# Two blocks' gathers and weighted sums placed among the turns of the loop over expert groups

## Chip, cores and metric

The kernel runs on one core of a Trainium2 chip. The metric is the time of one execution on the device in microseconds (us). A profiled execution has a span (first to last instruction of the core) and its own time, which is a little longer. Engines are named as the profile names them: PE is TensorE, DVE is VectorE, ACT is ScalarE, POOL is GpSimd, SP is SyncE, whose queue issues the plain and the transposing DMAs.

## The reference, cut to what matters

An activation x of 16 sequences x 256 tokens x 128 channels passes six residual stages: a mixture of experts, an attention, the same mixture of experts again, a dense feed-forward stage, a windowed attention, and the dense stage again. Each stage works on a layer norm of x.

```python
x = x + 0.5 * _L0_ffn_ref(_layernorm(x), router_w, expert_bias, w_gate, w_down, w_gate_shared, w_down_shared)
x = x + _L0_attn_ref(_layernorm(x), qkv_w, qkv_b, out_w, out_b, decay_alpha)      # 16 heads of 8, decay over distance
x = x + 0.5 * _L0_ffn_ref(_layernorm(x), ...)                                     # the same weights
x = x + 0.5 * _L1_ffn_ref(_layernorm(x), W1, b1, W2, b2, scale)                   # 128 -> 512 -> 128, gelu
x = x + _L1_attn_ref(_layernorm(x), Wq, bq, Wk, bk, Wv, bv, Wo, bo)               # windows of 32 keys
x = x + 0.5 * _L1_ffn_ref(_layernorm(x), ...)

# the mixture of experts: 160 experts, 8 of them for each token
probs = sigmoid(x @ router_w.T + expert_bias)
top_w, top_idx = top_k(probs, 8)                      # weights divided by their sum, times 2.5
h1 = silu(einsum('th,eih->eti', x, w_gate))           # 128 -> 64 in each expert
routed = einsum('eti,ehi->th', h1 * weight, w_down)   # 64 -> 128, summed over the token's 8 experts
```

## The kernel before, in words

The 4096 tokens form 8 blocks of 512, and a block 4 tiles of 128 tokens. The kernel has two layers, each with three parts.

Routing (`route`, `scatter`): for each block the router picks 8 experts for each token and gives each of the 8 copies a slot in a DRAM array `xg`, which is cut into tiles of 128 slots. A tile belongs to one expert. Tiles are given out in the order of the blocks, so a block's slots lie in the first 160 + 32 x (block + 1) tiles. GpSimd scatters the token rows there with indirect DMAs, 8 for each tile of tokens. For layer 1 this part runs among the attention of layer 0.

Loop over expert groups (`experts`, lines 439, 603, 995 and 1322): the 416 tiles are taken in 104 groups of 4. A turn has a part on each engine. SP loads group i with a transposing DMA (line 449), which may run 6 groups ahead (it waits for `hid_full`, the gate matmuls of group i - 6), and behind load i it issues the store of group i - 14 to the DRAM array `yg` (line 453). PE does the gate matmuls of group i (627, 629), the transposes of group i - 3 (641), high halves and then low halves, and the down matmuls of group i - 5 (654). DVE reduces the gate sums of group i (1332), copies low halves of group i - 4 (1359), forms the gated product of group i - 1 (1342) and the low halves of group i - 2 (1350). ACT makes high halves (1010), copies them (1018), copies the result of group i - 6 out of PSUM (1025) and computes tanh (1003). Buffers between the engines are double; the store buffers are five.

Behind the loop, gather and combine: for each tile of tokens GpSimd reads the 8 result rows of each token with 8 indirect DMAs (`gather`, line 521) into one of two buffers `yk`, and DVE sums them with their weights into x (`combine`, lines 1383 to 1392: nine instructions). Gather waits once for the stores of all 104 groups and then, for each tile, until the tile two before it has been summed.

Attention (`proj`, `attention`, `out`; in layer 1 also `ffn` before and after): block by block. `proj` normalizes a block (DVE 1180 to 1195, ACT 964, PE 545), and projects it with pairs of matmuls (685, 691) of which ACT takes the two halves (1050, 1064). Attention takes the 32 head and sequence units of a block two at a time, as 16 pairs; a pair has a maximum on DVE (1426). There are 128 pairs in a layer. Other stages of later and earlier blocks are strung among the pairs.

What sets the order of work: a list of events, one for all engines, each a stage and a slot in it. `attention_phase` gives every slot a time in units of a pair, `at` makes the events, `Order.run` sorts them and hands out the two PSUM banks `b_f` in that order. `program` then lets each engine emit the code of its slots in the order of the list. Each engine runs its own instructions in that order, and semaphores tie the engines together; so the time of an event only says what stands before and behind it on its engine. In this list the loop over groups is one event. In layer 1, `ffn(0, 1)`, the feed-forward stage of block 1, has times from -7, so it stands before attention on every engine.

The scratch area `arena` is used by the loop (loaded groups, hidden values, store buffers) and later by the attention (queries, keys, `xn0`). The keys of layer 1 (`kst1`) need zeroed pads, which GpSimd fills (line 516) behind its wait for the stores.

## Time and profile before

| | |
|---|---|
| median of 3 runs | 2608.77 us (2602.56 to 2613.29) |
| profiled execution, its own time | 2606.46 us |
| its span | 2604.7 us |
| mean granted clock of PE | 0.813 |
| busy: PE, DVE, ACT, POOL | 1677.3, 1634.8, 1231.3, 1036.1 us |

In the profile, layer 0's loop over groups lies at about 404 to 661 us and layer 1's at about 1524 to 1786 us; attention 0 runs from about 742 to 1430 us, attention 1 from about 1944 us to the end. A row of the timeline has the start in us, the duration in us, the engine, the line in the code, the operation, what it writes and reads with shapes, and how many instructions are merged in it; in square brackets stands the idle time of the engine before it and what ended it.

### The profile page before, as it was taken

The numbers are of one execution on the slowest core, as the hardware profiler recorded it, in microseconds if no ns is written. First come the engines' busy times: TensorE is split into PE (matmuls) and PEld (weight loads), VectorE is DVE, ScalarE is ACT, GpSimd is POOL, SyncE is SP. The second block draws the span as 40 slices with busy tenths as digits, with TensorE's granted clock in tenths as the row PEclk, the third lists the DMA queues.
The fourth block names the chain that finished last, engine by engine and source line by source line (L and its number), as shares of the span: only waits on it lengthen the run. The fifth ranks groups of instructions, "written<-read, shape, count | busy, mean of one in ns | idle before, by whom it ended". The sixth has DMA issues, their size and how long they took to land.

```text
span 2604.7 us, 48336 instructions
## 1 busy us (share of the span) xinstructions
PE 1677.3 (64%) x16306; PEld 1065.8 (41%) x16306; DVE 1634.8 (63%) x5099; ACT 1231.3 (47%) x2217; POOL 1036.1 (40%) x1041
## 2 busy tenths in 40 slices
PE   1212115777189887887998237773448888888886
PEld 1111114555134444444554135552225555555554
DVE  5787856878345768668666748773445556555443
ACT  1211115888135544544554048883215556565554
POOL 4777771000666566666134620004664324420000
PEclk9655558999569888888998579997558889898898
DMA  9533219999211111111000169994111101100000
GB/s 376 218 114 127 87 48 175 222 210 216 73 43 45 36 42 44 47 46 45 15 27 33 45 136 218 216 213 125 43 47 31 26 24 33 33 19 6 6 6 9
DMA packets 381003, 229.46 MB, mean 88 GB/s; under 512 B 240736, under 2 KB 355552, under 8 KB 379104
## 3 DMA queue, kind: packets, MB, share of 16 engines
q1 hardware_dynamic: 348000, 159.19, 25.8%
q0 software_dynamic: 32768, 67.17, 8.8%
q8 instruction: 142, 2.33, 0.4%
q14 instruction: 93, 0.76, 0.1%
HBM read 54.29 MB, written 117.44 MB: 66 GB/s over the span
## 4 chain that ended last, share of the span: by engine, by line
PE 38%; DVE 24%; issue 16%; POOL 13%; ACT 7%; DMA 1%; DVEq 0%; SPq 0%; ACTq 0%; POOLq 0%
POOL xg L504 12%; PE bank L654 4%; PE bank L685 3%; DVE nmax L1426 3%; PE two_k L775 3%; PE bank L814 3%; DVE rarea L1284 3%; PE two_q L743 3%; PE two_k L627 2%; PE bank L892 2%; PE bank L904 2%; DVE arena L1359 2%; PE two_q L751 2%; PE two_k L787 2%; POOL yk L521 2%
## 5 line engine op out<-in xcount | busy, mean ns | idle before, releaser
L521 POOL DMA_INDIRECT yk<-yg,idx_all x512 | 491.9, 961 | 696.0 <-DVE xs_all L1392 282.6
L504 POOL DMA_INDIRECT xg<-rarea,idx_all x512 | 527.9, 1031 | 328.0 <-DVE idx_all L1277 174.6
L1426 DVE TENSOR_REDUCE nmax<-two_q 128x4 f32<-128x1024 f32 (+1 forms) x256 | 261.6, 1022 | 261.1 <-PE two_q L751 258.5
L1088 ACT ACTIVATE arena<-two_k 128x1024 f32<-128x1024 f32 (+1 forms) x256 | 220.9, 863 | 259.9 <-PE two_k L793 258.5
L1332 DVE TENSOR_REDUCE arena<-two_k 128x256 f32<-128x512 f32 x208 | 143.7, 691 | 166.8 <-PE two_k L629 166.5
L545 PE MATMUL bank<-con,xn 128*128 128x128 f32 x128 | 28.7, 365 | 314.5 <-ACT xn L964 258.5
L964 ACT ACTIVATE xn<-xs_all,ln 128x128 f32<-128x128 f32 x128 | 52.6, 482 | 282.7 <-DVE ln L1195 282.7
L627 PE MATMUL two_k<-wg,arena 128*128 x832 | 124.7, 231 | 76.7 <-DMA arena<-xg 75.1
L1284 DVE SCALAR_TENSOR_TENSOR rarea<-rarea,s 128x160 bf16<-128x160 f32 x512 | 166.5, 381 | 3.8
L654 PE MATMUL bank<-wd,arena 128*128 x1664 | 135.4, 222 | 49.7 <-DVE arena L1359 33.9
L775 PE MATMUL two_k<-con,alphaI 128*128 128x256 f16 x1024 | 155.4, 302 | 4.5 <-ACT arena L1088 4.5
L685 PE MATMUL bank<-xT,parx 128*128 128x512 f32 x224 | 147.1, 744 | 7.3 <-DVE rarea L1492 4.6
L1010 ACT CAST arena<-arena 128x512 f16<-128x512 f32 x208 | 128.6, 618 | 48.2 <-DVE arena L1342 48.0
L545 PEld LDWEIGHTS bank<-con,xn 128*128 128x128 f32 x128 | 19.1, 183 | 319.9 <-ACT xn L964 235.4
L1003 ACT ACTIVATE arena<-arena 128x256 f32<-128x256 f32 x208 | 86.7, 417 | 129.6 <-DVE arena L1332 121.0
L1080 ACT ACTIVATE arena<-bank,con 128x128 f16<-128x128 f32 x256 | 79.9, 364 | 142.6 <-PE bank L762 141.8
L1350 DVE TENSOR_TENSOR arena<-arena 128x512 f16<-128x512 f32 x208 | 142.0, 683 | 0.0
L654 PEld LDWEIGHTS bank<-wd,arena 128*128 128x128 f16 x1664 | 95.4, 97 | 88.4 <-issue 84.4
L775 PEld LDWEIGHTS two_k<-con,alphaI 128*128 128x128 f16 x1024 | 109.0, 109 | 55.0 <-issue 34.5
L787 PE MATMUL two_k<-arena,con 32*128 32x256 f16 (+2 forms) x1280 | 131.2, 249 | 0.0
L743 PE MATMUL two_q<-con,alphaI 128*128 128x256 f16 x512 | 86.8, 298 | 64.4 <-DVE nmax L1426 64.4
L641 PE MATMUL two_q<-con,arena 128*128 128x128 f16 x832 | 81.1, 220 | 72.1 <-ACT arena L1018 61.3
(171 smaller groups left out, 4029.3 us busy)
## 6 DMA issues: line engine op xcount, KB each, us to landing
yg<-arena SPq DMA_DIRECT2D x208, 256.0 KB, 3.1
xg<-yk SPq DMA_DIRECT2D x52, 512.0 KB, 11.6
arena<-wdown SPq DMA_DIRECT2D x8, 1280.0 KB, 7.2
xg<-rarea,idx_all POOLq DMA_INDIRECT x512
yk<-yg,idx_all POOLq DMA_INDIRECT x512
arena<-wgate SPq DMA_DIRECT2D x4, 1280.0 KB, 15.0
arena<-xg SPq DMA_TRANSPOSE x208, 3.7
xs_all<-x SPq DMA_DIRECT2D x8, 256.0 KB, 8.6
```

The source lines that it names most:

```text
L504: nc.gpsimd.indirect_dma_start(xg, bass.IndirectOffsetOnAxis(idx_all[:, b, c:c + 1], 0), xrow[:, b % 2, t, :], None).then_inc(scattered[b ...
L521: nc.gpsimd.indirect_dma_start(yk[:, n % YBUF, k, :], None, yg, bass.IndirectOffsetOnAxis(idx_all[:, s, c:c + 1], 0)).then_inc(gathered[n ...
L627: nc.tensor.matmul(e_g[g % 2][:, t * P:(t + 1) * P], xh, w[:, bass.ds(e, P)], start=(t == 0), stop=False, skip_group_check=True)
L654: mm = nc.tensor.matmul(e_y[g % 2][:, t * D:(t + 1) * D], hT[:, g % 2, h, t * P:(t + 1) * P], w[:, bass.ds(e, P)], start=(t == 0 and h == ...
L685: nc.tensor.matmul(b_f[k][:, :], wq[:, n * P:(n + 1) * P], mid, start=True, stop=False, skip_group_check=True).then_inc(fill_full[k], 1)
L743: nc.tensor.matmul(b_q[j][:, qt * 256:qt * 256 + keys], lhs, rhs, start=(qt == 0), stop=False, skip_group_check=True)
L775: nc.tensor.matmul(b_k[j][:, kt * SEQ:(kt + 1) * SEQ], alphaI[:, half, h, :], c16("nd")[:, (1 - kt) * P:(3 - kt) * P], start=(kt == 0 and ...
L787: nc.tensor.matmul(b_k[j][:, c:c + nq], c16("ones", rows), nmaxT2[rows, K % 2, q0:q0 + nq], start=False, stop=False, skip_group_check=True)
L1088: nc.scalar.activation(pbuf[:, i:i + 2, 0:COLS[a]], two_k[:, :, 0:COLS[a]], ACT.Exp).then_inc(exp_done, 1)
L1284: ins = nc.vector.scalar_tensor_tensor(out=dump[:, k, :], in0=slot_[:, t, :], scalar=s8[:, t, k:k + 1], in1=probs[:, t, :], op0=ALU.is_equ ...
L1332: nc.vector.tensor_reduce(hs[:, g % 2, :, :], halves.rearrange("p t h n -> p t n h"), AX.X, ALU.add).then_inc(hs_ready, 1)
L1426: nc.vector.tensor_reduce(nmax[:, k % 2, c:c + 64].rearrange("p (j c) -> p j c", j=2)[:, :, 0:QT], two_q[:, :, :].rearrange("p j (t k) -> ...
```

## The change

The loop becomes 110 events, one a turn, and its events are sorted together with those of attention. Gather and combine of blocks 0 and 1 get times among the turns, in both layers: gather from turn 62, combine from 67.4, one tile every 4.6 turns, the second block 18.4 turns behind the first. Only DVE's part of the loop is cut at the turns; PE, ACT and SP still emit theirs at the first event. In DVE's order the eight sums of a layer come behind turns 67, 71, 76, 81, 85, 90, 94 and 99. A gather of block s waits only for the stores of the first `needed(s)` groups, 48 for block 0, 56 for block 1, and reads only those rows of `yg`. GpSimd's order holds nothing else there, so block 2's gather follows at once (in layer 1 behind the pads). ACT at the end of the loop and DVE at the start of attention wait for all stores. The pads are filled in an event of their own behind the loop. In layer 0 the projection of block 1 begins at pair 3 and not 5, and in layer 1 the feed-forward stage of block 1 moves from times -7 to 0.5 to times 0.2 to 6, that of block 2 from -0.4 to 7.2, the projection of block 1 from 0.9 to 8.2, and two of block 2's four sums from before attention to behind its start.

```diff
-            "attention": 2 * (PAIRS + DRAIN), "experts": 1}[kind]
+            "attention": 2 * (PAIRS + DRAIN), "experts": XGROUPS + 6}[kind]
...
+def needed(s):
+
+    return (EXPERTS + (s + 1) * TILES * TOPK) // XG
+
+
+def experts_phase(l):
+
+    timed = at(("experts", l), -1000, 1)
+    for s in range(2):
+        timed += at(("gather", l, s), 62 + 18.4 * s - 1000, 4.6)
+        timed += at(("combine", l, s), 67.4 + 18.4 * s - 1000, 4.6)
+    return timed
...
         w = BPAIRS * s
+        if s >= 2:
+            timed += at(("gather", a, s), *((w - 37.8, 3.5) if a == 0 else (w - 46.1, 3)))
         if a == 0:
-            first = {0: -60, 1: -28}.get(s, w - 37.8)
-            timed += at(("gather", a, s), first, 3.5)
-            timed += at(("combine", a, s), *((-56, 3) if s == 0 else (-2, 2.2) if s == 1 else (max(w - 34.3, 11 * s - 15.5), 3.4)))
-            timed += at(("proj", a, s), *((5, 6.2, 6.9, 7.3, 7.7, 0.46) if s == 1 else
+            if s >= 2:
+                timed += at(("combine", a, s), max(w - 34.3, 11 * s - 15.5), 3.4)
+            timed += at(("proj", a, s), *((3, 4.2, 4.9, 5.3, 5.7, 0.55) if s == 1 else
...
-            first = {0: -80, 1: -60}.get(s, w - 46.1)
-            timed += at(("gather", a, s), first, 3)
-            timed += at(("combine", a, s), *((-75, 3) if s == 0 else (-20, 3) if s == 1 else (w - 42.6, 3)))
-            timed += at(("ffn", 0, s), *((-7, -6.2, -5.45, 0.42) if s == 1 else
+            if s >= 2:
+                timed += at(("combine", a, s), *((-8, -3, 0, 3.5) if s == 2 else (w - 42.6, 3)))
+            timed += at(("ffn", 0, s), *((0.2, 1.2, 1.9, 0.33) if s == 1 else (7.2, 8.3, 9, 0.4) if s == 2 else
                                          (w - 32.4, w - 31.2, w - 30.45, 0.5)))
-            timed += at(("proj", a, s), *((0.9, 2, 2.8, 3.3, 3.8, 0.8) if s == 1 else
+            timed += at(("proj", a, s), *((8.2, 9.2, 9.7, 10.1, 10.5, 0.38) if s == 1 else
...
-for part_ in (first_phase(), [(0, ("experts", 0), 0)], attention_phase(0), [(k, ("table", 1), k) for k in range(3)],
-              [(0, ("experts", 1), 0)], attention_phase(1)):
+for part_ in (first_phase(), experts_phase(0) + attention_phase(0), [(k, ("table", 1), k) for k in range(3)],
+              experts_phase(1) + attention_phase(1)):
...
+        def stores_of(k, groups):
+            return len([g for g in range(groups) if g % YST == k])
...
-                    if s == 0 and t == 0:
+                    if t == 0:
                         for k in range(YST):
-                            done = len([g for g in range((l + 1) * XGROUPS) if g % YST == k])
-                            pool.wait_ge(y_stored[k], 16 * done)
-                        if l == 1:
-                            nc.gpsimd.memset(kst1, 0.0).then_inc(pads_ready, 1)
+                            pool.wait_ge(y_stored[k], 16 * stores_of(k, l * XGROUPS + needed(s)))
                     if n >= YBUF:
                         pool.wait_ge(combined, n - YBUF + 1)
...
-                        nc.gpsimd.indirect_dma_start(yk[:, n % YBUF, k, :], None, yg,
+                        nc.gpsimd.indirect_dma_start(yk[:, n % YBUF, k, :], None, yg[0:needed(s) * XG * P, :],
...
+            def experts(l):
+                if l == 1:
+                    yield XGROUPS + 5
+
+                    for k in range(YST):
+                        pool.wait_ge(y_stored[k], 16 * stores_of(k, 2 * XGROUPS))
+                    nc.gpsimd.memset(kst1, 0.0).then_inc(pads_ready, 1)
...
                     if i < XGROUPS:
                         tanh(i)
+
+                for k in range(YST):
+                    act.wait_ge(y_stored[k], 16 * stores_of(k, (l + 1) * XGROUPS))
...
             def experts(l):
-                yield 0
...
                 for i in range(XGROUPS + 4):
+                    yield i
...
             def attention(a):
+                for k in range(YST):
+                    dve.wait_ge(y_stored[k], 16 * stores_of(k, (a + 1) * XGROUPS))
```

## Rows read from the trace of the kernel before

**Rows 1.** Page, the span in forty slices: granted clock of PE in tenths.

```profile
PEclk9655558999569888888998579997558889898898
```

**Rows 2.** Timeline behind the loop of layer 0.

```profile
660.61 0.58 ACT L1025 COPY arena<-bank 128x512 f32<-128x512 f32 x1 [0.46 <-PE bank L654]
...
664.31 0.98 POOL L521 DMA_INDIRECT yk<-yg,idx_all  x1 [261.63 <-DMA yg<-arena]
...
675.68 0.29 DVE L1383 TENSOR_SCALAR ysum<-yk,w_all 128x128 f32<-128x128 f32 x1 [16.83 <-DMA yk<-yg,idx_all]
...
712.14 1.65 ACT L964 ACTIVATE arena<-xs_all,ln 128x128 f32<-128x128 f32 x4 [50.94 <-DVE ln L1195]
...
713.89 1.09 PE L545 MATMUL bank<-con,arena 128*128 128x128 f32 x4 [53.31 <-issue]
...
743.90 1.23 DVE L1426 TENSOR_REDUCE nmax<-two_q 128x4 f32<-128x1024 f32 x1 [0.45 <-PE two_q L751]
```

**Rows 3.** Timeline behind the loop of layer 1.

```profile
1789.34 2.02 POOL L516 MEMSET arena<- 128x2304 f16 x1 [267.25 <-DMA yg<-arena]
...
1839.59 1.65 ACT L964 ACTIVATE xn<-xs_all,ln 128x128 f32<-128x128 f32 x4 [53.66 <-DVE ln L1195]
...
1861.57 0.29 DVE L1383 TENSOR_SCALAR ysum<-yk,w_all 128x128 f32<-128x128 f32 x1
...
1866.54 0.87 DVE L1180 BATCH_NORM_STATS2 stats<-xs_all 128x6 f32<-128x128 f32 x4
...
1872.05 1.11 PE L545 MATMUL bank<-con,arena 128*128 128x128 f32 x4 [11.82 <-ACT arena L964]
...
1877.15 1.92 PE L685 MATMUL bank<-xT,parx 128*128 128x512 f32 x2
...
1880.24 1.91 PE L685 MATMUL bank<-xT,parx 128*128 128x512 f32 x2
...
1905.61 0.29 DVE L1383 TENSOR_SCALAR ysum<-yk,w_all 128x128 f32<-128x128 f32 x1 [7.42 <-DMA yk<-yg,idx_all]
...
1946.97 0.82 DVE L1426 TENSOR_REDUCE nmax<-two_q 128x4 f32<-128x640 f32 x1
```

**Rows 4.** Timeline of DVE: maxima of pairs 80, 96 and 112, layer 1.

```profile
2361.25 0.82 DVE L1426 TENSOR_REDUCE nmax<-two_q 128x4 f32<-128x640 f32 x1
...
2441.47 0.82 DVE L1426 TENSOR_REDUCE nmax<-two_q 128x4 f32<-128x640 f32 x1 [0.21 <-PE two_q L751]
...
2510.00 0.82 DVE L1426 TENSOR_REDUCE nmax<-two_q 128x4 f32<-128x640 f32 x1 [0.21 <-PE two_q L751]
```

**Rows 5.** Groups by line, 420 to 650 us: busy, mean ns, idle before and its releasers.

```profile
L1332 DVE TENSOR_REDUCE arena<-two_k 128x256 f32<-128x512 f32 x95 | 65.7, 691 | 43.9 <-PE two_k L629 43.8
```

**Rows 6.** Timeline of one turn and the next turn's transposes.

```profile
564.57 0.69 DVE L1332 TENSOR_REDUCE arena<-two_k 128x256 f32<-128x512 f32 x1 [0.57 <-PE two_k L629]
...
565.84 0.68 DVE L1350 TENSOR_TENSOR arena<-arena 128x512 f16<-128x512 f32 x1
...
568.01 0.39 PE L641 MATMUL bank<-con,arena 128*128 128x128 f16 x4
```

**Rows 7.** Windows; columns: busy us (instructions) of each engine, clock, DMA share, GB/s.

```profile
48.00:62.00 14.00, 0.00 (x0) 0.00 (x0) 13.58 (x80) 2.33 (x1) 10.28 (x10) 1.00 1.03 396
...
662.00:663.00 1.00, 0.00 (x0) 0.00 (x0) 0.00 (x0) 0.00 (x0) 0.00 (x0) 0.69 0.88 264
...
670.00:675.00 5.00, 0.00 (x0) 0.00 (x0) 0.00 (x0) 0.00 (x0) 3.78 (x5) 0.50 0.21 56
```

**Rows 8.** DMA in the loop, 420 to 650 us: queue's share; transposing loads, us to landing.

```profile
q1 hardware_dynamic: 149447, 49.59, 107.8%
...
arena<-xg SPq DMA_TRANSPOSE x93, 3.7
```

**Rows 9.** Single lines: duration in ns, least, median and most.

```profile
L1380 DVE SCALAR_TENSOR_TENSOR xs_all<-yk,w_all,xs_all x256: 335/344/353, 675.9 to 2350.5; 128x128 f32<-128x128 f32 x128
...
L504 POOL DMA_INDIRECT xg<-rarea,idx_all x512: 952/958/3183, 48.9 to 1521.1; - x171
```

More of the change, by code:

```diff
@@ L528, in _ @@
             program({"weights": idle, "route": idle, "scatter": scatter, "table": idle, "gather": gather, "combine": idle, "ffn": idle,
-                     "proj": idle, "out": idle, "attention": idle, "experts": idle})
+                     "proj": idle, "out": idle, "attention": idle, "experts": experts})
         @block.tensor
```

## The prediction, made before the change was run

> **What bounds the kernel now.** I first read the page for the whole [rows 1]: the fortieths of PE's granted clock, 65 us each, stand at 9 from the 8th to the 10th and fall to 5 and 6 in the 11th and 12th; they stand at 9 up to the 27th and fall to 5 in the 29th and 30th. The high stretches are the loops over the expert groups, and what follows each is a hole. Then I read the timeline of both holes.
>
> Behind the loop of layer 0 [rows 2], ScalarE copies the last group at 660.61, the last store has landed when GpSimd starts its first gather at 664.31, and ScalarE does nothing until 712.14. In between GpSimd makes 4 x 8 gathers for block 0 and VectorE sums them; the first eight gathers and their landing take 11.4 us (664.31 to 675.68). PE starts at 713.89 and the first maximum of attention runs at 743.90. Behind the loop of layer 1 [rows 3] the same hole reaches from 1789.34 (the fill of the pads, then the gathers) to 1839.59, and there is a second one: the first PE work of block 0's projection is at 1872.05, yet the first maximum comes at 1946.97, since the feed-forward stage of block 1 stands in each engine's order ahead of attention and waits for block 1's gathers, whose tile is first summed at 1905.61. So TensorE, VectorE and ScalarE wait for a chain on GpSimd. Inside the loops it is otherwise: GpSimd idles, and a group takes 230 us / 95 = 2.42 us, VectorE waiting 43.9 / 95 = 0.46 us of it for PE's matmuls [rows 5].
>
> **The change, part by part.** Blocks 0 and 1 need only groups under 48 and 56, so their 64 gathers and 8 sums a layer run beside groups 57 to 100.
>
> *Removed, layer 0.* ScalarE still waits for all stores, as its buffers lie over theirs: it can start where GpSimd did. 712.14 - 664.31 = **47.8 us** [rows 2]. VectorE's statistics for block 0 are then done in the wait for the stores. The four sums of block 1 no longer stand between the first maxima; they take 2.48 us each (two in 1866.54 - 1861.57 = 4.97, [rows 3]), 9.9 us of VectorE in a stretch where the pipeline fills anyway. Ends 0 and 9.9; I take **3**, nearer the lower end, because PE is filling the pipeline at half clock there whatever VectorE does. Projection 1 starts two pairs earlier; same work, nothing.
>
> *Removed, layer 1.* First hole: 1839.59 - 1789.34 = **50.3 us**. Two sums of block 1 between block 0's feed-forward and its projection: **5.0 us**. Second hole: from the first matmul of the projection to the first maximum is 1946.97 - 1872.05 = 74.9 us; undisturbed in layer 0 it is 743.90 - 713.89 = 30.0 us with eight matmul pairs, and a pair costs 1880.24 - 1877.15 = 3.09 us [rows 3]. Layer 1 has six: 30.0 - 6.2 = 23.8. That saves **51.1 us**.
>
> *Given back, layer 1.* The feed-forward of block 1 lay before attention and now lies among the first 16 pairs, followed by that of block 2 and projection 1. The block of pairs 80 to 95 carries one feed-forward more than that of pairs 96 to 111, and both lack sums: (2441.47 - 2361.25) - (2510.00 - 2441.47) = 80.2 - 68.5 = 11.7 us [rows 4]. I take **-12**; the upper end is 17, as the clock is low in the first pairs. Two sums of block 2 also move behind the start of attention: 0 to 5.0 us of VectorE, **-2**, since VectorE has gaps there. The pads' fill (GpSimd) is no longer ahead of any gather that is due; its reader comes four projections later: nothing; were that cover gone, 2.0 us.
>
> *Added, both loops.* A sum holds VectorE for 2.48 us between two turns. VectorE was going to wait 0.46, so the next reduction is 2.0 us late. The nearest reader on PE is the transpose of the low halves: they are ready at 565.84 + 0.68 = 566.52 and read at 568.01, 1.5 us later [rows 6]. So PE is pushed by 0.5 us, and by more in a turn in which it runs tighter; say 0.9. VectorE needs 1.95 us of a 2.42 us turn (564.57 to 566.52) and regains 0.47 in each, 2.2 us in the 4.6 turns to the next sum: no pile-up. Behind the sum on VectorE wait the reduction, ScalarE's tanh and the gated product; they have two buffers. 8 x 0.9 = 7 us.
>
> In the hole GpSimd is busy 3.78 of 5 us, a gather of 0.95 us every 1.25, and the DMA engines 0.21 [rows 7]. 64 gathers are 16.8 us of all DMA engines, in a loop where the hardware queue alone shows 107.8% [rows 8]. At the start of the kernel, with the engines at 1.03 and 396 GB/s, ten indirect DMAs of GpSimd still took 10.28 us [rows 7], so the issue hardly suffers, and the transposed loads are six groups deep and land in 3.7 us [rows 8]. I take 2 us. Loop total **-9 per layer**; ends 0 (work is added, none taken away) and 19.8 + 16.8 = 36.6. It lies near the lower end because the wait that VectorE has is measured and the loads have slack.
>
> The gathers are in time: group 47's store is issued behind load 61, which waits for the matmuls of group 55, so GpSimd starts at about turn 57; the first sum is behind turn 67, 24 us later, against 11.4. A later tile waits for the sum two before it, 9.2 turns or 22 us ahead. GpSimd's queue holds nothing else there; block 2's first gather moves up behind them. The added waits for stores on ScalarE and VectorE end with the last store, as ScalarE's start above assumes.
>
> *A rule against it.* VectorE's sums read two tensors and GpSimd reads its indices; 256 of the sums' products lie within 335 to 353 ns, though most ran beside gathers [rows 9]: no sign that one engine blocks the other. The Trainium skill, SBUF — State Buffer, section "Who interferes with whom", says that a VectorE instruction with two SBUF inputs and a GpSimd instruction that reads SBUF exclude each other by a lock on the shared port. By that rule each gather could hold back the loop's VectorE work too, and the time would be that of rival 4. The trace does not agree.
>
> **Sum.** Layer 0: 47.8 + 3 - 9 = 41.8. Layer 1: 50.3 + 5.0 + 51.1 - 12 - 2 - 9 = 83.4. Together 125.2 us. The profiled execution took 2606.5 us, 2.3 under the median: 2606.5 - 125.2 = 2481.3; against the median 2483.6. I forecast **2483 us**.
>
> *The clock* is no term: it falls within 2 us of PE's last matmul (0.69 in 662 to 663, [rows 7]), and at least 5 us still pass before block 0's transposes, so the projections run at the lower level as now.
>
> **Rivals.**
> 1. *The loop pays in full*: each sum 2.48 us, and the gathers' traffic some 6 us a layer. 2 x 25.8 in place of 2 x 9: 2483 + 34 = 2517 us. For it: the DMA share. Against: VectorE's measured idle time. 16%.
> 2. *The loop pays nothing*, or the clock outlasts the short gap: 2483 - 18 = 2465 us, with the clock some 10 us less. 9%.
> 3. *Slower: the gathers are late.* Each shares the engines with the transposed loads. If one takes longer than VectorE's interval allows, VectorE waits for it inside the loop and everything behind it. It decides at a pitch where 8 gathers exceed 4.6 turns (11.1 us) by (125 + 18) / 16 = 8.9 us: 2.5 us for each gather, twice today's 1.25. One of the scatters took 3.18 us [rows 9]; at 3.48 us pitch a tile takes 27.8, 16.7 too many, and 16 tiles lose 267: 2465 + 267 = 2732 us. Against: [rows 7]. 4%.
> 4. *GpSimd holds VectorE back*: 64 gathers of 0.95 us block it a layer, 122 us in all: 2605 us, no change. It is what the lock told above would do; [rows 9] speak against. 3%.
> 5. *It doesn't do what it says*: the stores of the needed groups land later than worked out, so that VectorE waits once or twice in each loop for the gathers, up to 24 us: 2483 + 2 x 24 = 2531 us. 4%.
>
> **How the numbers follow.** The forecast case has 64% and reaches from 2466 to 2500. To hold 8 in 10 the range takes in most of rival 2 and the lower half of rival 1: 2458 to 2514 us. About 0.5%, 13 us, is what a measurement of this kernel can tell from no change. Faster are the forecast and rivals 1, 2 and 5: 93%; the same rival 4: 3%; slower rival 3: 4%.
>
> **What would show it.** In the changed profile: GpSimd's gathers of blocks 0 and 1 beside the loop at a pitch near 1.25 us; eight sums of 2.5 us among the turns, with no wait for gathers ahead; the time from the first to the last group longer by some 9 us; ScalarE's first normalization about 4 us behind its last copy; in layer 1 some 24 us from the first matmul of the projection to the first maximum, and a first block of 16 pairs about 14 us longer than now. Wrong would be: a loop longer by 20 us or more (rival 1), sums that wait for gathers (3 and 5), or products of the loop that take longer than now (4).

## The result and the profile after the change

| | before | changed |
|---|---|---|
| median of four runs, us | 2609.11 | 2493.64 |
| lowest and highest, us | 2602.56 to 2613.29 | 2480.13 to 2496.5 |
| profiled execution, us (span) | 2606.5 (2604.7) | 2495.35 (2493.5) |
| mean granted clock of PE | 0.813 | 0.817 |

The ratio is 0.9549, with a 95% interval from 0.9509 to 0.959: the change takes 115.5 us off the median and 111.2 us off the profiled span. The forecast was 2483 us in a range from 2458 to 2514.

First the page of the changed kernel: its row of PE's granted clock, slices of 62 us now, and two of its costliest groups.

```profile
PEclk7555556999879988898998759998678998999897
...
L535 POOL DMA_INDIRECT yk<-yg,idx_all x512 | 503.6, 984 | 807.8 <-DVE xs_all L1417 375.6
...
L1356 DVE TENSOR_REDUCE arena<-two_k 128x256 f32<-128x512 f32 x208 | 143.7, 691 | 150.0 <-PE two_k L651 146.6
```

Both holes of [rows 1] are smaller: behind the loop of layer 0, in the 11th and 12th slice, stand an 8 and a 7 where 5 and 6 stood, and behind that of layer 1, in the 29th and 30th, a 6 and a 7 in place of two 5s. The timeline behind the loop of layer 0 answers to [rows 2]:

```profile
663.25 0.69 DVE L1356 TENSOR_REDUCE arena<-two_k 128x256 f32<-128x512 f32 x1 [0.35 <-PE two_k L651]
...
671.52 0.59 ACT L1047 COPY arena<-bank 128x512 f32<-128x512 f32 x1 [0.66 <-PE bank L676]
...
674.92 1.65 ACT L986 ACTIVATE arena<-xs_all,ln 128x128 f32<-128x128 f32 x4 [2.81 <-DMA yg<-arena]
...
676.66 1.09 PE L567 MATMUL bank<-con,arena 128*128 128x128 f32 x4 [5.18 <-issue]
...
706.78 1.23 DVE L1453 TENSOR_REDUCE nmax<-two_q 128x4 f32<-128x1024 f32 x1 [0.61 <-PE two_q L773]
```

ScalarE's first normalization waits 2.81 us for the last store and for nothing else, 3.4 us behind its last copy. Before, it came 51.5 us behind it (712.14 - 660.61). And the same behind the loop of layer 1, which answers to [rows 3]:

```profile
1753.27 0.59 ACT L1047 COPY arena<-bank 128x512 f32<-128x512 f32 x1 [0.51 <-PE bank L676]
...
1756.37 1.65 ACT L986 ACTIVATE xn<-xs_all,ln 128x128 f32<-128x128 f32 x4 [2.51 <-DMA yg<-arena]
...
1783.92 1.12 PE L567 MATMUL bank<-con,arena 128*128 128x128 f32 x4 [6.84 <-ACT arena L986]
...
1808.13 0.82 DVE L1453 TENSOR_REDUCE nmax<-two_q 128x4 f32<-128x640 f32 x1 [0.62 <-PE two_q L773]
```

From the projection's first matmul to the first maximum it is now 1808.13 - 1783.92 = 24.2 us, and was 74.9.

To lay the two executions side by side I cut each at three kinds of points: a loop's first and last reduction (turns 0 and 103), attention's first maximum, and every 16th maximum after it (a block). Most of what follows is told in these lengths, in us:

| stretch | before | changed | difference |
|---|---|---|---|
| loop, layer 0 (turns 67 to 103 of it) | 244.3 (88.0) | 254.5 (94.5) | +10.2 |
| last turn to first maximum, layer 0 | 91.3 | 43.5 | -47.8 |
| first and second block, layer 0 | 68.3, 77.5 | 62.9, 78.9 | -5.4, +1.4 |
| loop, layer 1 (turns 67 to 103) | 249.0 (89.3) | 258.3 (97.0) | +9.4 |
| last turn to first maximum, layer 1 | 169.8 | 62.8 | -107.0 |
| first block, layer 1 | 67.4 | 95.8 | +28.4 |

They add up to -110.8; the spans differ by 111.2. So in this pair of profiles the whole gain is accounted for at these six places, and one of them gives back twice what was forecast: the first block of attention in layer 1.

One sum as it stands in the changed loop; the timeline, all engines:

```profile
570.63 0.28 DVE L1408 TENSOR_SCALAR ysum<-yk,w_all 128x128 f32<-128x128 f32 x1
...
572.78 0.29 DVE L1417 TENSOR_TENSOR xs_all<-xs_all,ysum 128x128 f32<-128x128 f32 x1
...
573.11 0.69 DVE L1356 TENSOR_REDUCE arena<-two_k 128x256 f32<-128x512 f32 x1
...
573.34 0.95 POOL L535 DMA_INDIRECT yk<-yg,idx_all  x1 [9.01 <-DVE xs_all L1417]
...
574.38 0.69 DVE L1374 TENSOR_TENSOR arena<-arena 128x512 f16<-128x512 f32 x1
...
575.12 0.60 PE L663 MATMUL bank<-con,arena 128*128 128x128 f16 x4 [1.28 <-DVE arena L1374]
```

The sum holds VectorE from 570.63 to 573.07. The reduction behind it has no wait in brackets: its matmuls were done. The low halves are ready at 574.38 + 0.69 = 575.07, and PE's transposes waited 1.28 us for them. In [rows 6] the same transposes ran 1.5 us after their data. And the sum frees a buffer: GpSimd's next eight gathers start at 573.34, behind 9.01 us without work, so the gathers are ahead and VectorE never waits for them.

### The profile page after: what moved, and what is told of

It reads as the page before. It is cut to its first block, busy times and chain, and to the rows that moved or that the text cites. A ratio compares the mean times of both kernels' runs of the same rounds, so it can differ in the third digit from the quotient of the medians.

```text
span 2493.5 us, 48404 instructions
## 1 busy us (share of the span) xinstructions
PE 1681.9 (67%) x16306; PEld 1075.9 (43%) x16306; DVE 1633.1 (65%) x5099; ACT 1234.1 (49%) x2223; POOL 1049.4 (42%) x1041
## 3 DMA queue, kind: packets, MB, share of 16 engines
q1 hardware_dynamic: 348000, 159.19, 27.2%
## 4 chain that ended last, share of the span: by engine, by line
PE 39%; DVE 27%; POOL 12%; issue 12%; ACT 8%; DMA 1%; SPq 1%; DVEq 1%; ACTq 0%; POOLq 0%
POOL xg L521 12%; PE bank L707 4%; PE bank L676 3%; DVE nmax L1453 3%; PE bank L836 3%; PE two_k L797 3%; PE two_q L765 3%; DVE rarea L1309 3%; PE bank L926 2%; PE bank L914 2%; PE two_k L649 2%; DVE arena L1383 2%; PE two_q L773 2%; PE two_k L809 2%; DVE xs_all L1405 2%
## 5 line engine op out<-in xcount | busy, mean ns | idle before, releaser
L535 POOL DMA_INDIRECT yk<-yg,idx_all x512 | 503.6, 984 | 807.8 <-DVE xs_all L1417 375.6
L1113 ACT ACTIVATE arena<-two_k 128x1024 f32<-128x1024 f32 (+1 forms) x256 | 221.2, 864 | 260.2 <-PE two_k L815 258.1
L676 PE MATMUL bank<-wd,arena 128*128 x1664 | 141.2, 229 | 45.0 <-DVE arena L1383 24.9
L676 PEld LDWEIGHTS bank<-wd,arena 128*128 128x128 f16 x1664 | 101.2, 101 | 81.5 <-issue 77.3
L663 PE MATMUL two_q<-con,arena 128*128 128x128 f16 x832 | 85.1, 228 | 68.5 <-ACT arena L1040 49.8
L649 PEld LDWEIGHTS two_k<-wg,arena 128*128 128x128 f16 x832 | 84.2, 101 | 104.2 <-issue 83.7
## 6 DMA issues: line engine op xcount, KB each, us to landing
xg<-yk SPq DMA_DIRECT2D x52, 512.0 KB, 11.7
```

The costliest lines, as they stand in the source:

```text
L535: nc.gpsimd.indirect_dma_start(yk[:, n % YBUF, k, :], None, yg[0:needed(s) * XG * P, :], bass.IndirectOffsetOnAxis(idx_all[:, s, c:c + 1], ...
L649: nc.tensor.matmul(e_g[g % 2][:, t * P:(t + 1) * P], xh, w[:, bass.ds(e, P)], start=(t == 0), stop=False, skip_group_check=True)
L676: mm = nc.tensor.matmul(e_y[g % 2][:, t * D:(t + 1) * D], hT[:, g % 2, h, t * P:(t + 1) * P], w[:, bass.ds(e, P)], start=(t == 0 and h == ...
L1113: nc.scalar.activation(pbuf[:, i:i + 2, 0:COLS[a]], two_k[:, :, 0:COLS[a]], ACT.Exp).then_inc(exp_done, 1)
```

## The experiments

In each I give the edit against the changed kernel. "Before" stands for a run of the kernel before on the same chip. The executions of one kernel differ by 17 us and more from each other (the changed kernel's, run again, took 2478.4 to 2495.7), so a difference of a few us in the total is read from the stretches rather than from the median. The stretches vary too. Seven profiles have the changed loop in layer 0 (the one above and runs 1, 2, 7, 8, 9 and 12): its turns 67 to 103 took 94.5 to 97.1 us, 96.1 in the mean, and the profile above is the lowest of them. There is no run 6.

**1. Only layer 0 changed.** Does each layer give what was worked out for it, or does one pay for the other?

```diff
-    for s in range(2):
+    for s in range(2 if l == 0 else 0):
         timed += at(("gather", l, s), 62 + 18.4 * s - 1000, 4.6)
```

and attention of layer 1 gets the times of the kernel before.

> Only layer 0 is changed; layer 1's gathers, sums and attention times are as before. Theory (gains and losses of the two layers are separate terms): in the changed kernel's trace layer 0 gained 42 us and layer 1 gained 97.6 up to the first maximum and gave 28.4 back in the first block, 69 in all. So 2609 - 42 = 2567 us, first block of layer 1 again 67 us. Rival (the long first block comes from layer 0, for example through a later clock or a later scatter): the first block of layer 1 stays above 85 us and the time is near 2585.

Measured: 2562.77 us, ratio 0.9836 [0.9808, 0.9864]: 39.9 us under before's 2602.67, where 41.8 were worked out. Its loops take 253.8 and 248.5 us, the holes 43.6 and 169.5, and layer 1's first block is back at 68.5. As far as these stretches can tell, the layers are independent, and the longer first block belongs to layer 1's part of the change.

**2. The old times of layer 1's stages.** The change does two things in layer 1: it moves the gathers and sums into the loop, and it gives block 1's feed-forward, projection and block 2's sums later times. This run keeps the first and takes back the second.

```diff
-                timed += at(("combine", a, s), *((-8, -3, 0, 3.5) if s == 2 else (w - 42.6, 3)))
+                timed += at(("combine", a, s), w - 42.6, 3)
-            timed += at(("ffn", 0, s), *((0.2, 1.2, 1.9, 0.33) if s == 1 else (7.2, 8.3, 9, 0.4) if s == 2 else
+            timed += at(("ffn", 0, s), *((-7, -6.2, -5.45, 0.42) if s == 1 else
-            timed += at(("proj", a, s), *((8.2, 9.2, 9.7, 10.1, 10.5, 0.38) if s == 1 else
+            timed += at(("proj", a, s), *((0.9, 2, 2.8, 3.3, 3.8, 0.8) if s == 1 else
```

> Gathers and sums of blocks 0 and 1 stay in the loops, but in layer 1 the feed-forward stages, the projection of block 1 and block 2's sums get the times of the kernel before, so that the feed-forward of block 1 stands ahead of attention beside block 0's projection. Theory (13 of the 28 us that the first block lost are chains of short dependent steps that hold PE idle between the first pairs; beside the projection they cost less): first block back to 67 to 75 us, first maximum 10 to 20 us later than in the changed kernel, total 2480 to 2493. Rival (it is PE's work that only moved): what the first block regains is lost ahead of it, total 2494 or more.

Measured: 2483.26 us, ratio 0.9546 [0.9516, 0.9575], no different from the changed kernel's 0.9549. Two rows of its timeline, one sum of block 2 and the first maximum:

```profile
1793.41 0.29 DVE L1408 TENSOR_SCALAR ysum<-yk,w_all 128x128 f32<-128x128 f32 x1 [5.24 <-DMA yk<-yg,idx_all]
...
1831.54 0.82 DVE L1453 TENSOR_REDUCE nmax<-two_q 128x4 f32<-128x640 f32 x1 [0.42 <-DVE xs_all L1527]
```

The first maximum comes 90.0 us behind the last turn instead of 62.8, and the first block takes 67.1 us instead of 95.8: 27.2 lost, 28.7 won. The total lies where the expectation's theory had it, but the first maximum comes later than its 10 to 20 us, and what the block wins is lost ahead of it, as the rival said. Whether block 1's feed-forward stands ahead of attention or among its first pairs makes no difference that shows. What frees layer 1 is that the gathers are done; the new times only move the same work. In this run part of the later start is a wait for block 2's gathers, as the first row shows, so the balance is a little flattering for the new times.

**3 and 4. The loop without gathers, and without sums.** Which of the two costs the loop its ten microseconds?

```diff
                 (gathers)
+                    if s < 2:
+                        continue
```

(the sums then run on what the buffers hold and don't wait), and

```diff
                 (sums, behind the wait for the gathers)
+                    if s < 2:
+                        dve.sem_inc(combined, 1)
+                        continue
```

> Leaves out the 64 gathers of blocks 0 and 1 in each layer (the sums run on what the buffers hold); everything else is as in the changed kernel. The loops were 10.2 and 9.4 us longer than before. Theory A (VectorE's sums cause it, 0.9 us each): loops still 7 to 9 us longer than before, total 2489 to 2493. Theory B (the gathers' traffic beside the transposed loads causes it): loops at most 3 us longer than before, total about 2478.

> Leaves out the sums of blocks 0 and 1 in each layer; the 64 gathers run in the loop as in the changed kernel, and VectorE only waits for them and frees the buffers. Theory A (VectorE's sums): loops at most 3 us longer than before, total about 2478. Theory B (the gathers' traffic): loops still 7 to 9 us longer, total 2489 to 2493.

Measured: without the gathers 2491.1 us, ratio 0.9562 [0.9535, 0.9589]; without the sums 2470.54 us, ratio 0.9494 [0.9467, 0.9522]. Turn 67 and turn 103 of layer 0, DVE's timeline, in the changed kernel:

```profile
568.76 0.69 DVE L1356 TENSOR_REDUCE arena<-two_k 128x256 f32<-128x512 f32 x1 [0.42 <-PE two_k L651]
...
663.25 0.69 DVE L1356 TENSOR_REDUCE arena<-two_k 128x256 f32<-128x512 f32 x1 [0.35 <-PE two_k L651]
```

and in the kernel without the sums:

```profile
565.31 0.69 DVE L1356 TENSOR_REDUCE arena<-two_k 128x256 f32<-128x512 f32 x1 [0.30 <-PE two_k L651]
...
651.30 0.69 DVE L1356 TENSOR_REDUCE arena<-two_k 128x256 f32<-128x512 f32 x1
```

These 36 turns take 94.5 us with both, 94.6 without the gathers and 86.0 without the sums; in layer 1 it is 97.0, 95.0 and 88.0, and before the change 88.0 and 89.3. So the sums are what costs: (94.5 - 86.0) / 8 = 1.1 us each. For the gathers this pair is too coarse. The 94.6 is up to 2.5 us under the seven profiles with both (1.5 under their mean), and the whole loops without gathers are 8.9 and 7.3 us longer than before, where with both it is 10.2 and 9.4; without the sums, on the other hand, the gathers cost nothing that shows.

The waits alone don't make up what a sum costs. The windows of turns 67 to 103 in layer 0 and layer 1, for the kernel before, the changed kernel and the kernel without sums (columns: us, then busy us and instructions of PE, PEld, DVE, ACT and POOL, PE's clock, DMA share, GB/s):

```profile
564.57:652.61 88.04, 66.15 (x864) 50.66 (x864) 70.26 (x145) 73.40 (x145) 0.00 (x0) 0.98 1.01 211
1687.94:1777.20 89.26, 65.78 (x864) 49.39 (x864) 70.35 (x144) 74.44 (x145) 0.00 (x0) 1.00 0.97 211
```

```profile
568.76:663.25 94.49, 69.79 (x864) 54.40 (x864) 88.35 (x216) 70.96 (x145) 61.28 (x61) 0.93 1.15 243
1648.25:1745.30 97.05, 73.04 (x865) 58.79 (x866) 88.28 (x217) 71.04 (x146) 50.09 (x48) 0.86 1.08 231
```

```profile
565.31:651.30 85.99, 66.30 (x864) 50.61 (x864) 70.96 (x144) 70.33 (x145) 62.64 (x63) 0.98 1.20 262
1626.36:1714.32 87.96, 66.36 (x864) 50.58 (x864) 72.07 (x145) 68.82 (x146) 49.53 (x48) 0.98 1.18 252
```

The matmuls are the same 864, and with the sums they keep PE busy for 3.5 us more in layer 0 and 6.7 more in layer 1, at a granted clock of 0.93 and 0.86 in place of 0.98. The rest of the 8.5 and 9.1 us, 5.0 and 2.4, is idle time of PE. So between two fifths and three quarters of what the sums cost is the lower of PE's two levels, 1.2 and 2.4 GHz, coming in for part of the loop. In all profiles with whole sums this clock is 0.84 to 0.95 in these turns, without gathers too (0.91), with halves (runs 5 and 10) 0.96 to 0.98. PE's added idle time may be what brings the clock down; no run shows it.

**5. Each sum in two halves.** If a sum costs what is left when the slack of the low halves is used up, two pieces of about half its 2.48 us should fit into it.

```diff
-            "combine": 4,
+            "combine": 8,
+def sums(stage, apart, *when):
+    *head, start, step = when
+    four = head + [start + step * n for n in range(4 - len(head))]
+    return [(t + apart * half, stage, 2 * n + half) for n, t in enumerate(four) for half in range(2)]
-        timed += at(("combine", l, s), 67.4 + 18.4 * s - 1000, 4.6)
+        timed += sums(("combine", l, s), 2.3, 66.4 + 18.4 * s - 1000, 4.6)
...
+                        if k == TOPK // 2:
+                            settle(ins)
+                            yield 2 * t + 1
```

> The changed kernel with each sum cut in two halves of four products, the halves 2.3 turns apart in the loops. Leaving the sums out shortened turns 67 to 103 by 8 to 9 us a layer. Theory (a sum costs what of its 2.48 us is more than VectorE's idle 0.46 us and the 1.5 us that the low halves are ready ahead of their reader): a half of 1.3 us fits under both, the loops come within 2 us of the kernel before, total 12 to 16 us under the changed kernel. Rival (VectorE's added work counts in full or by a fixed share, however it is cut): loops as long as in the changed kernel, same total.

Measured: 2481.87 us, ratio 0.9536 [0.9511, 0.956]. Turns 67 to 103 take 89.4 and 89.5 us. The first halves hold VectorE for 1.1 us and the second for 1.5. The timeline of the second half of a sum and the transposes behind it:

```profile
572.21 0.35 DVE L1412 SCALAR_TENSOR_TENSOR ysum<-yk,w_all,ysum 128x128 f32<-128x128 f32 x1
...
573.71 0.69 DVE L1363 TENSOR_REDUCE arena<-two_k 128x256 f32<-128x512 f32 x1
...
575.72 0.40 PE L670 MATMUL bank<-con,arena 128*128 128x128 f16 x4 [0.22 <-DVE arena L1381]
```

The reduction comes 1.5 us behind the start of the half, where it came 2.5 us behind the start of a whole sum, and the transposes wait 0.22 us in place of 1.28. Layer 0's stretch is 5.1 us shorter and layer 1's 7.5 than in the changed kernel of the profile above. Against the changed kernel's run on the same chip (the ninth, below) the profiled span is 13.7 us shorter, but that run's profiled execution was its longest; by the medians it is 3.6 us, and the intervals lie over each other. The expectation had 12 to 16 us for the total, and loops within 2 us of the kernel before; layer 1's is 1.3 longer, layer 0's 5.4, and 4.1 of this lie in turns 0 to 66, where no sum runs. In the loop the effect is shown; in the total it is not settled.

**7. Block 1's feed-forward beside block 0's projection.** The first block of layer 1 is the one place where the change gives back more than was worked out. Its window, then that of the kernel before:

```profile
1808.13:1903.89 95.76, 69.80 (x664) 45.97 (x664) 56.21 (x186) 51.26 (x90) 43.21 (x45) 0.81 0.12 31
```

```profile
1946.97:2014.38 67.41, 54.80 (x592) 34.06 (x592) 38.88 (x118) 38.20 (x71) 25.05 (x27) 0.85 0.10 26
```

PE has 15.0 us more to do, and besides stands idle for 26.0 us instead of 12.6. The view of its waits in the first window (us in all, times, longest us), and the changed kernel's timeline:

```profile
PE bank L567 <- ACT xn L986: 7.9, 2, 6.8
PE bank L903 <- ACT rarea L1149: 4.9, 2, 2.9
PE bank L903 <- DVE rarea L1508: 4.6, 2, 3.1
```

```profile
1808.87 0.28 DVE L1408 TENSOR_SCALAR ysum<-yk,w_all 128x128 f32<-128x128 f32 x1
...
1811.34 0.87 DVE L1205 BATCH_NORM_STATS2 stats<-xs_all 128x6 f32<-128x128 f32 x4
...
1816.92 1.12 PE L567 MATMUL bank<-con,xn 128*128 128x128 f32 x4 [6.82 <-ACT xn L986]
...
1824.31 0.51 PE L903 MATMUL bank<-rarea 16*128 16x512 f16 x1 [3.12 <-DVE rarea L1508]
...
1878.98 1.28 ACT L1113 ACT_TABLE_LOAD   x1
...
1880.99 1.28 ACT L1149 ACT_TABLE_LOAD   x1
...
1883.27 0.58 PE L903 MATMUL bank<-rarea 16*128 16x512 f16 x1 [2.85 <-ACT rarea L1149]
...
1883.96 0.75 DVE L1519 SCALAR_TENSOR_TENSOR rarea<-bank,par,parx 128x512 f32<-128x512 f32 x1 [10.15 <-PE bank L903]
```

A feed-forward begins with a chain of short steps that need each other: a sum of block 2 stands ahead of it on VectorE, then the statistics, ScalarE's normalization, and only at 1816.92 PE's transposes, behind a wait of 6.82 us. Placed ahead of attention, the same chain has no pairs to hold up.

There is a second candidate. ScalarE does the pairs' exponentials (L1113) and the feed-forward's gelu (L1149), and each time it goes from the one to the other the trace has a table load of 1.28 us. The first block has 11 of them in the changed kernel and 5 in the kernel before, 7.7 us more of ScalarE. Two stand ahead of the gelu for which PE waits at 1883.27, and all of PE's waits for this line come to 6.0 us, against 2.0 before.

I tried the feed-forward beside block 0's projection, with block 2's a little earlier and block 1's projection seven pairs earlier:

```diff
-            timed += at(("ffn", 0, s), *((0.2, 1.2, 1.9, 0.33) if s == 1 else (7.2, 8.3, 9, 0.4) if s == 2 else
+            timed += at(("ffn", 0, s), *((-15.1, -13.9, -13.1, 0.75) if s == 1 else (4.2, 5.2, 5.9, 0.4) if s == 2 else
-            timed += at(("proj", a, s), *((8.2, 9.2, 9.7, 10.1, 10.5, 0.38) if s == 1 else
+            timed += at(("proj", a, s), *((1, 2.2, 3, 3.5, 4, 0.6) if s == 1 else
```

> The changed kernel with only layer 1's times altered: block 1's feed-forward stands beside block 0's projection, ahead of attention and ahead of block 2's sums, and block 2's feed-forward and block 1's projection start earlier. With the old times the first maximum came 27 us later and the first block was 28 us shorter, and part of these 27 us were waits for block 2's gathers. Theory (those waits are what ate the gain): first maximum about 17 us later than in the changed kernel, first block 27 us shorter, total 8 to 12 us under it. Rival (at PE's lower clock the feed-forward costs ahead of attention what it costs within): total within 5 us of the changed kernel.

Measured: 2479.34 us, ratio 0.9516 [0.9491, 0.9541]. The first maximum comes 12.7 us later (76.4 against 63.7 in run 9), the first block is 20.5 us shorter (76.3 against 96.8). By the medians that is 6.1 us under run 9, with intervals that overlap: the right direction, but between the 8 to 12 of the theory and the rival's 5, so it decides for neither. The block is back at 5 table loads, too, so the run doesn't part the chain from them.

**8. The start of that chain moved.** If the chain's wait alone is the cost, it should do to normalize block 1 early. The edit moves more than that: the new list of times brings the transposes and the next 16 matmuls (L894) ahead of the first maximum as well, and starts the other slots 2.3 pairs earlier.

```diff
-            timed += at(("ffn", 0, s), *((0.2, 1.2, 1.9, 0.33) if s == 1 else
+            timed += at(("ffn", 0, s), *((-15.1, -13.9, -12.9, -0.5, 0.3, 0.33) if s == 1 else
```

> The changed kernel with only the normalization and the transposes of block 1's feed-forward moved ahead of attention, beside block 0's projection. In the changed kernel's trace PE stands still for 6.8 us between the second and the third pair until this normalization is done. Theory (the first block's extra idle time of PE comes from such chains): first block some 6 us shorter, total 4 to 7 us under the changed kernel. Rival (the time shows up at the next chain of the block): total within 2 us.

Measured: 2497.45 us, ratio 0.958 [0.9553, 0.9607], against 0.9538 in run 9. The first block is 14.0 us shorter (it has 7 table loads), but the first maximum comes 13.0 us later, and nothing is won: by the medians it is 12.0 us more than run 9, with intervals that just touch. The theory that the wait is pure loss, to be had back by moving the first steps, fell: to stand ahead of attention they delay attention by as much.

**9. The changed kernel again**, on the chip of runs 5, 7 and 8.

> The changed kernel itself, for comparison on this chip with the other three: ratio 0.955 to the kernel before.

Measured: 2485.45 us, ratio 0.9538 [0.9515, 0.9561]. Loops of 255.7 and 257.8 us, holes of 43.5 and 63.7, a first block of 96.8 in layer 1: these repeat within 1.2 us, turns 67 to 103 within 2.2. Its profiled execution took 2495.69 us, the longest of its five.

**10. Halves and the new place together.** Runs 5 and 7 in one kernel.

> Both alterations at once: the sums cut in halves, and block 1's feed-forward beside block 0's projection with block 2's and projection 1 earlier. Alone, the halves made the two loops together 13.5 us shorter in the profiled execution, yet the medians differed by 4 only; the altered times gave 6 us in the medians. Theory (both savings are real and add up): 10 to 20 us under the changed kernel on the same chip, turns 67 to 103 again 89 to 90 us. Rival (what the loops save is lost behind them): 6 us or less under it.

Measured: 2485.45 us, ratio 0.954 [0.9521, 0.9558], against 0.9576 [0.9553, 0.9599] for the changed kernel on the same chip (run 12), 11.1 us apart by the medians. The loops are 249.5 and 250.6 us against 255.6 and 257.7; in layer 1 the first maximum comes 8.3 us later, and from there to the end it takes 677.5 us in place of 689.5. It is 0.4% under the changed kernel on its chip, and the intervals still touch: I call it a probable gain and no more.

**11. More sum in the loop.** If slack is what keeps a sum cheap, then whatever is added on top has none left and is paid in full.

```diff
+                    if s < 2:
+                        for j in range(TOPK):
+                            settle(nc.vector.scalar_tensor_tensor(out=ysum[:], in0=yk[:, n % YBUF, j, :],
+                                                                  scalar=w8_all[:, s, t * TOPK + j:t * TOPK + j + 1], in1=res,
+                                                                  op0=ALU.mult, op1=ALU.add))
```

The eight products are overwritten by the sum that follows, so nothing that is computed changes.

> The changed kernel with eight more instructions ahead of each sum of blocks 0 and 1, each followed by a wait for it, which write the scratch tile that the sum then overwrites; they double VectorE's time for a sum, to about 5 us. Turns 67 to 103 took 94.5 to 97 us in the changed kernel and 86 to 89 without sums. Theory (what exceeds VectorE's idle time and the lead of the low halves is paid in full): each sum costs 2.5 us more, turns 67 to 103 come to 113 to 117 us, total 36 to 42 us over the changed kernel. Rival (a sum costs a fixed share of its length, a third to two fifths): 103 to 106 us, total 13 to 20 us over it.

Measured: 2540.16 us, ratio 0.9743 [0.9717, 0.977]. The extra part in its timeline, and the first operation of the sum behind it:

```profile
582.63 3.08 DVE L1410 SCALAR_TENSOR_TENSOR ysum<-yk,w_all,xs_all 128x128 f32<-128x128 f32 x8
...
585.75 0.29 DVE L1413 TENSOR_SCALAR ysum<-yk,w_all 128x128 f32<-128x128 f32 x1
```

It came out as 3.12 us (585.75 - 582.63) and not the 2.5 that the expectation had. Turns 67 to 103 take 120.6 and 120.5 us, above the 113 to 117 of the theory and far from the rival's 103 to 106, against 96.0 and 98.1 in run 12: 24.6 / 8 = 3.1 and 22.4 / 8 = 2.8 us for each. In the total it is 43.6 us for 16 x 3.12 = 49.9 added.

**12. The changed kernel a third time**, on the chip of runs 10 and 11.

> The changed kernel itself, for comparison on this chip with the other two: ratio 0.954 to 0.955 to the kernel before.

Measured: 2496.55 us, ratio 0.9576 [0.9553, 0.9599], a little above the expectation; the stretches of the result's table are those of run 9 and of the first profile within 3 us.

Here are four sizes of VectorE work put between two turns, with turns 67 to 103 of layer 0 and the cost of a piece, counted from the 86.0 us of the kernel without sums (the halves are runs 5 and 10):

| pieces | turns 67 to 103, us | cost of one, us |
|---|---|---|
| none (gathers only) | 86.0 | |
| 16 of 1.1 or 1.5 us | 89.4 to 90.1 | 0.2 to 0.3 |
| 8 of 2.48 us | 94.5 to 97.1 | 1.1 to 1.4 |
| 8 of 5.60 us | 120.6 | 4.3 |

The first 1.0 to 1.4 us of a piece are nearly free, and what lies beyond them is paid for. A part of the price can be seen in PE's waits. PE's waits from 565 to 655 us that ended with the low halves of VectorE, in the view of waits (us in all, times, longest us), for whole sums, halves and the enlarged sums:

```profile
PE bank L663 <- DVE arena L1374: 6.7, 7, 1.6
```

```profile
PE bank L670 <- DVE arena L1381: 1.8, 6, 0.4
```

```profile
PE bank L663 <- DVE arena L1374: 24.8, 6, 4.9
```

The kernels without sums and before the change have no such wait in that window. For the enlarged sums the 24.8 us are most of the 34.6 that they cost this stretch. For whole sums the account is looser: 6.7 of 8.5 us here, but in run 12 only 3.6 for 10.0, the rest being other waits and the matmuls at the lower clock. The enlarged sums have PE's clock at 0.79 and 0.78, and 8.6 and 9.6 us more of PE's busy time than without sums, for the same matmuls.

The 88.0 us of the kernel before, with no pieces and no gathers, lie 2.0 above the 86.0; counted from there, a whole sum costs 0.8 to 1.1 us. Layer 1 has the loop without either in two profiles, 89.3 before and 88.6 in run 1, and 88.0 with gathers alone. I can't say which start is the truer.

## Why the prediction was right, and where it was off

**ScalarE's start, layer 0** (47.8): the mechanism is the one told. From the last turn to ScalarE's first normalization it was 712.14 - 652.61 = 59.5 us and is 674.92 - 663.25 = 11.7, which is 47.8 less. The normalization was to follow the last copy by about 4 us; it follows by 3.4.

**Block 1's sums out of the first pairs, layer 0** (3, between 0 and 9.9): the first block is 5.4 us shorter and the second 1.4 longer, 4.0 together. That the low clock hides the rest of the 9.9 was argued, and no run tests it.

**Layer 1's three removed terms** (50.3 + 5.0 + 51.1 = 106.4): the last turn to the first maximum went from 169.8 to 62.8, which is 107.0. The length of the projection, estimated at 23.8 us from layer 0's and the price of a pair, is 24.2.

**Both loops** (-9 each, between 0 and 36.6): +10.2 and +9.4, which is nearer than the working deserves. The sums and gathers of the loop can answer only for turns 67 to 103, +6.5 and +7.7. Turns 57 to 67 are 0.6 and 1.3 us shorter. In turns 0 to 57, before the first gather, the changed loops are 4.3 and 2.9 us longer at the same work, and from one profile of the changed loop to the next these turns vary by about as much (132.1 to 135.5 and 135.3 to 138.1; before 131.2 and 134.9). The 9 was 7 for the sums and 2 for the gathers. The 7 is borne out; the 2 is within the 0 to 2.5 that run 3 leaves open.

The slack formula held in its form: nearly nothing below the slack, all of what lies beyond. It took 0.46 + 1.5 = 1.96 us to be free, where 1.0 to 1.4 are, and it had no term for PE's clock inside the loop: the forecast looked at the clock only behind it. Against the kernel without sums, PE's added idle time is 0.6 and 0.3 us for a sum (5.0 and 2.4 in all), near the 0.5 of push that was worked out from [rows 6]; the slower matmuls add 0.4 and 0.8 (3.5 and 6.7). The step from 0.5 to 0.9, "for tighter turns", was a guess, and that it covered the clock is luck. The wait on PE's transposes, 1.28 us at the first sum, is the one that the prediction named. The halves, which the formula makes free, cost 0.2 to 0.3 us, and the added 3.12 us were paid in full.

**"Given back, layer 1"** (-12 and -2) is the term that was mis-sized: the first block took 28.4 us more and not 14. The size of 11.7 was read off two late blocks that differ by one feed-forward [rows 4], and for TensorE's work it was nearly right: 15.0 us more busy time. Its upper end of 17, for the low clock, would have covered that. What it left out is the 13.4 us of additional idle time of PE. In the first block two feed-forwards and a projection stand close together, and each begins with a chain across VectorE, ScalarE and PE during which PE has too little else queued ahead of it: the wait of 6.82 us at 1816.92 for the normalization and those of 5.2 us in all for VectorE's factors (L1508, L1519; 1.2 before) are of this kind. The 4.0 us more that it waits for the gelu (6.0 against 2.0) stand behind ScalarE's table loads, 11 in place of 5. The late block of [rows 4] has 8 where the one behind it has 4, so the 11.7 holds four of them, and the first block got six. Chains and table loads came and went together in the runs that moved the stage (run 2: the block back at 67.1, 5 loads; run 7: 76.3, 5; run 8: 82.8, 7), so how much of the 13.4 us belongs to each isn't shown. No placement by itself won back more than some 6 us in the total, since ahead of attention the same work delays the first maximum. How much could be saved at all stays open.

**The sum** of terms was 125.2 and the spans gave 111.2. The miss of 14.0 is the 14.4 of that one block; the others cancel.

**The clock** as no term: behind the loops this holds. PE stands still from its last group to 676.66, the page's slice falls as before, and the projection ran at the lower of the two levels in both kernels, before and changed:

```profile
713.89:743.90 30.01, 23.05 (x44) 8.29 (x44) 3.29 (x13) 11.58 (x17) 15.46 (x17) 0.50 0.15 38
```

```profile
676.66:706.78 30.12, 23.06 (x44) 8.30 (x44) 0.88 (x4) 11.58 (x17) 0.00 (x0) 0.50 0.00 1
```

In layer 1 it is 0.53 from the projection's first matmul to the first maximum before and 0.50 after, and still 0.50 while PE is idle from 1810.1 to 1816.9. Inside the loops it doesn't hold, as told above.

**The rivals.** That the loop pays in full (1) was ruled out by a loop longer by 10 us and not 25.8, and it is what run 11 shows for the part beyond the slack. That it pays nothing (2) nearly holds for the halves alone. Against late gathers (3) and late stores (5) stand GpSimd's waits inside the loop, once its first gather has gone out (from 540 to 655 us; us in all, times, longest). They are for buffers, which is the wait of one that is ahead:

```profile
POOL yk L535 <- DVE xs_all L1417: 19.4, 6, 9.0
```

six waits of 19.4 us together, for VectorE's sum two tiles back, and for block 1's groups it waits only 0.53 us for a store (its gather at 583.92). The first gather of the loop was issued at 543.8, which is turn 57 as worked out. That GpSimd holds VectorE back (4) would have made the loops longer by 61 us each.

## What to carry to other kernels

Work moved beside a pipelined loop costs, piece by piece, what a piece has beyond the slack of the nearest reader: read the reader's distance from its data in one turn of the timeline, take less than that for the slack (here 1.96 us were read and 1.0 to 1.4 found), and cut the piece to that size where it can be cut. Then ask what the added gaps do to PE's clock: compare PE's busy time for the same matmuls in a window before and after. When a stage leaves the path ahead of another and comes to lie inside it, price not only its busy time but the chain that it begins with, and count the table loads where its function alternates on ScalarE with that of the destination. And where a gain of some 4% is spread over six places, cut both traces at the same events and account for the whole difference before explaining any of it.

## What the runs showed of the hardware

The gathers cost little or nothing beside DMA queues that were already full. The changed kernel from 540 to 660 us, the view of its DMA queues (packets, MB, share of 16 engines):

```profile
q1 hardware_dynamic: 71190, 24.08, 100.6%
q0 software_dynamic: 2336, 4.79, 14.3%
```

[Rows 8] had 107.8% for the hardware queue alone from 420 to 650 us, where the changed kernel has 105.5%. The window over 565 to 655 us has a DMA share of 1.20 at 252 GB/s, and turns 67 to 103 with gathers and no sums took no longer than without either (86.0 and 88.0 us against 88.0 and 89.3); beside the sums they may have cost up to 2.5 us a loop:

```profile
565.00:655.00 90.00, 66.06 (x820) 51.03 (x821) 83.13 (x203) 68.03 (x139) 55.79 (x56) 0.94 1.20 252
```

So a share of 100% or more, counted from the time that packets take, didn't mean that no more traffic fits.

Nor did GpSimd and VectorE hold each other up. Single lines of the changed kernel, duration in ns, least, median and most:

```profile
L535 POOL DMA_INDIRECT yk<-yg,idx_all x512: 942/947/1467, 543.8 to 2221.5; - x171
...
L1405 DVE SCALAR_TENSOR_TENSOR xs_all<-yk,w_all,xs_all x256: 335/347/354, 570.8 to 2236.2; 128x128 f32<-128x128 f32 x128
```

A product that reads two tensors took 335 to 354 ns while GpSimd was busy for 55.8 of 90 us beside it, as in [rows 9] before the change. The Trainium skill, SBUF — State Buffer, section "Who interferes with whom", has such a VectorE instruction and a GpSimd instruction that reads SBUF exclude each other by a lock; with indirect gathers this trace doesn't show it, in VectorE's durations or in the length of the loop. The same section takes a part of it back, as an inference: a tensor_tensor uses only the read side of the shared pair, and generating descriptors needs the write side (the sums' products are scalar_tensor_tensor, with two inputs too). That this is the reason here is not shown, but it is why the prediction's fourth rival needn't follow from the rule.

PE's clock fell inside a loop to which VectorE's sums and GpSimd's gathers were added, and none of PE's work. In turns 67 to 103 the same 864 matmuls took 66.2 and 65.8 us of PE's busy time at a granted clock of 0.98 and 1.00 before, 69.8 and 73.0 at 0.93 and 0.86 with the sums, and 74.9 and 76.0 at 0.79 and 0.78 with the enlarged ones. With the sums alone, in run 3, the clock was 0.91 in both layers.
